# The combine stage of a two-layer model rebuilt: gate dots made with the expert rows, rotation and c_proj in one accumulation, loads three deep

## What was changed

Stage 2 forms x + xn + c_proj_b on POOL and the dot of abel with its half of mix_w (POOL product, ScalarE sum), and the vector rot @ mix_w (rwb). Stage 4 adds b2 as the expert rows leave PSUM and writes each row's dot with rwb as a 257th column. In stage 5 the gate comes from gathered dots; the mixed rows are already weighted by it, and c_proj and the rotation sum in one PSUM group. Buffers are three deep, the biases come from broadcast tiles, and sigmoid and the root are made from exp and ln. The removed code stands in the listing above; sizes and order of the new code:

```diff
+YW = D + 1
+DEEP = 3
...
+        sp.wait_ge(s_xr, n + 1)
+        sp.dma_start(rows(xr_d)[:, ds(n * TPC, TPC), :], X[:, ds(n * TPC, TPC), :]).then_inc(s_xrd, 16)
...
+    sp.dma_start(b2b[:, :, :], b2.rearrange("(a e) n -> a e n", a=1).broadcast_to([P, E, D])).then_inc(s_b, 16)
...
+        xr = X[:, n * TPC:(n + 1) * TPC, :]
+        po.link(pool.tensor_tensor(xr, xr, XN[:, n * TPC:(n + 1) * TPC, :], ALU.add))
+        pool.tensor_tensor(xr, xr, bpj[:, :, :].broadcast_to(BIG), ALU.add).then_inc(s_xr, 1)
+        pool.wait_ge(s_ac, n + 2)
+        pool.wait_ge(s_adot, n)
+        pool.tensor_tensor(abm, ABc[:, :, :], mixw[:, 0:1, :].broadcast_to(BIG), ALU.mult).then_inc(s_abm, 1)
...
+    def gather(c):
         for t in range(TPC):
             for k in range(TOPK):
+                i = c * TPC + t
+                pool.indirect_dma_start(yg[:, c % DEEP, t, k, :], None, ys_d[:, :],
+                                        bass.IndirectOffsetOnAxis(ap=slot[:, i, k:k + 1], axis=0)).then_inc(s_yg[c % DEEP], 16)
+    def base(c):
+        pool.wait_ge(s_abg, c + 1)
+        o = inx[:, c % DEEP, 2, :, :]
+        pool.tensor_tensor(o, o, inx[:, c % DEEP, 1, :, :], ALU.add).then_inc(s_base, 1)
+    def biased(c):
+        pool.wait_ge(s_x1c, c + 1)
+        if c > 1:
+            pool.wait_ge(s_co[c % 2], 16 * (c // 2))
+        pool.tensor_tensor(x1o[:, c % 2, :, :], x1c[:, :, :], tbb[:, :, :].broadcast_to(BIG), ALU.add).then_inc(s_x1b, 1)
+    for c in range(DEEP):
+        gather(c)
+    pool.wait_ge(s_tw, 4 * 16)
+    base(0)
+    base(1)
+    for c in range(NC):
+        biased(c)
+        if c + DEEP < NC:
+            pool.wait_ge(s_mo, c + 1)
+            alone(pool)
+            gather(c + DEEP)
+        if c + 2 < NC:
+            base(c + 2)
...
+    def abel_gate(n):
+        act.wait_ge(s_abm, n + 1)
+        for t in range(TPC):
+            i = n * TPC + t
+            ins = act.activation(abm[:, t, :], abm[:, t, :], ACT.Copy, accum_out=adot[:, i:i + 1])
+        ins.then_inc(s_adot, 1)
...
+    abel_gate(NC - 1)
+    act.wait_ge(s_rw, KD + 1)
+    act.activation(rwb[:, :], ps[:, 5, 0:D], ACT.Copy)
...
+    act.preload_act_table_set(LOGEXP)
...
+    def gate_exp(c):
+        act.wait_ge(s_gz, c + 1)
+        act.activation(ge[:, c % 2, :], gz[:, c % 2, 0, :], ACT.Exp, scale=-1.0).then_inc(s_ge, 1)
+    def weighted(c):
+        act.wait_ge(s_gw, c + 1)
+        if c > 1:
+            act.wait_ge(s_mop, c - 1)
+        for t in range(TPC):
+            ins = act.activation(mot[:, c % 2, t, :], yg[:, c % DEEP, t, 0, 0:D], ACT.Copy, scale=gw[:, c % 2, 0, t:t + 1])
+        ins.then_inc(s_mo0, 1)
+        act.wait_ge(s_ci[c % DEEP], c // DEEP * 48 + 48)
+        for t in range(TPC):
+            ab = inx[:, c % DEEP, 1, t, :]
+            ins = act.activation(ab, ab, ACT.Copy, scale=gm[:, c % 2, t:t + 1])
+        ins.then_inc(s_abg, 1)
...
+    def last_columns(c):
+        act.wait_ge(s_x1t, c + 1)
+        if c:
+            act.wait_ge(s_x1d, c * 16)
+            act.wait_ge(s_tout, c)
+        act.activation(x1T[:, :, :], ps[:, 6:8, :], ACT.Copy).then_inc(s_x1T, 1)
+    def deviation_1(c):
+        act.wait_ge(s_x1e, c + 1)
+        ac.link(act.activation(x1l[:, :], x1e[:, :], ACT.Ln))
+        act.activation(x1r[:, :], x1l[:, :], ACT.Exp, scale=-0.5).then_inc(s_x1r, 1)
+    for c in range(2):
+        gate_exp(c)
+        weighted(c)
+        if c == 0:
+            front_columns(0)
+    for c in range(NC):
+        if c:
+            last_columns(c - 1)
+        if c + 1 < NC:
             front_columns(c + 1)
...
+        deviation_1(c)
+        if c + 2 < NC:
+            gate_exp(c + 2)
+            weighted(c + 2)
+    last_columns(NC - 1)
...
-        dve.tensor_copy(yb[:, par, :], ps[:, 7, 0:D]).then_inc(s_yb, 1)
+        e = dve.value_load(eidi[0:1, ds(i, 1)], min_val=0, max_val=E - 1)
+        y = yb[:, par, 0:D]
+        dve.tensor_tensor(y, ps[:, 7, 0:D], b2b[:, ds(e, 1), :].rearrange("p a n -> p (a n)"), ALU.add).then_inc(s_yr, 1)
+        dve.wait_ge(s_yr, i + 2)
+        dv.link(dve.tensor_tensor(yp[:, :], y, rwb[:, :], ALU.mult))
+        dve.tensor_reduce(yb[:, par, D:YW], yp[:, :], AX.X, ALU.add).then_inc(s_yb, 1)
...
+    def gate_in(c):
+        dve.wait_ge(s_yg[c % DEEP], (c // DEEP + 1) * (16 * TPC * TOPK))
+        z = gz[:, c % 2, :, :]
+        dv.link(dve.tensor_tensor(z, yg[:, c % DEEP, :, :, D].rearrange("p t k -> p k t"), wt[:, :, c * TPC:(c + 1) * TPC], ALU.mult))
+        dv.link(dve.tensor_tensor(z[:, 0, :], z[:, 0, :], z[:, 1, :], ALU.add))
+        dve.scalar_tensor_tensor(out=z[:, 0, :], in0=z[:, 0, :], scalar=mixb[:, 0:1], in1=adot[:, c * TPC:(c + 1) * TPC],
+                                 op0=ALU.add, op1=ALU.add).then_inc(s_gz, 1)
+    def gate_out(c):
+        dve.wait_ge(s_ge, c + 1)
+        g, e = gm[:, c % 2, :], ge[:, c % 2, :]
+        if c > 1:
+            dve.wait_ge(s_abg, c - 1)
+        dv.link(dve.tensor_scalar(e, e, 1.0, None, ALU.add))
+        dv.link(dve.reciprocal(e, e))
+        dv.mark(dve.tensor_scalar(g, e, -1.0, 1.0, ALU.mult, ALU.add))
+        g2 = ge[:, c % 2:c % 2 + 1, :].broadcast_to([P, TOPK, TPC])
+        dv.link(dve.tensor_tensor(gw[:, c % 2, :, :], wt[:, :, c * TPC:(c + 1) * TPC], g2, ALU.mult))
+        dve.sem_inc(s_gw, 1)
+    def moe(c):
+        dve.wait_ge(s_mo0, c + 1)
         for t in range(TPC):
+            m = mot[:, c % 2, t, :]
+            ins = dve.scalar_tensor_tensor(out=m, in0=yg[:, c % DEEP, t, 1, 0:D], scalar=gw[:, c % 2, 1, t:t + 1],
+                                           in1=m, op0=ALU.mult, op1=ALU.add)
+        ins.then_inc(s_mo, 1)
+    def joined(c):
+        dve.wait_ge(s_acc, c + 1)
+        dve.wait_ge(s_base, c + 1)
+        if c:
+            dve.wait_ge(s_x1b, c)
+        dve.tensor_tensor(x1c[:, :, :], inx[:, c % DEEP, 2, :, :], ps[:, 4:6, :].rearrange("p k (t n) -> p (k t) n", n=D),
+                          ALU.add).then_inc(s_x1c, 1)
+        dve.wait_ge(s_x1c, c + 1)
         for t in range(TPC):
             dv.mark(dve.bn_stats(x1s[:, t, :], x1c[:, t, :]))
         dv.settle()
         for t in range(TPC):
             dv.mark(dve.bn_aggr(x1v[:, t, :], x1s[:, t, :]))
         dv.settle()
+        dve.tensor_scalar(x1e[:, :], x1v[:, :, 1], EPS, None, ALU.add).then_inc(s_x1e, 1)
...
+    def normed(c):
+        dve.wait_ge(s_x1r, c + 1)
+        dv.link(dve.tensor_tensor(x1q[:, :], x1r[:, :], x1r[:, :], ALU.mult))
+        dv.link(dve.tensor_tensor(x1q[:, :], x1q[:, :], x1e[:, :], ALU.mult))
+        dv.link(dve.tensor_scalar(x1q[:, :], x1q[:, :], -0.5, 1.5, ALU.mult, ALU.add))
+        dv.link(dve.tensor_tensor(x1q[:, :], x1q[:, :], x1r[:, :], ALU.mult))
+        if c:
+            dve.wait_ge(s_x1t, c)
         for t in range(TPC):
+            ins = dve.tensor_scalar(x1n[:, t, :], x1c[:, t, :], x1v[:, t, 0:1], x1q[:, t:t + 1], ALU.subtract, ALU.mult)
+            dv.mark(ins)
+        dv.settle()
+        dve.sem_inc(s_x1n, 1)
+    def residual(c):
+        dve.wait_ge(s_tout, c + 1)
+        dve.wait_ge(s_x1b, c + 1)
+        o = x1o[:, c % 2, :, :]
+        dve.tensor_tensor(o, o, ps[:, 6:8, :].rearrange("p k (t n) -> p (k t) n", n=D), ALU.add).then_inc(s_res, 1)
+    for c in range(2):
+        gate_in(c)
+        gate_out(c)
+        moe(c)
+    for c in range(NC):
+        joined(c)
+        if c + 2 < NC:
+            gate_in(c + 2)
+        normed(c)
+        if c + 2 < NC:
+            gate_out(c + 2)
+        if c:
+            residual(c - 1)
+        if c + 2 < NC:
+            moe(c + 2)
...
+    def front(c):
+        pe.wait_ge(s_ci[c % DEEP], c // DEEP * 48 + 48)
+        if c:
+            pe.wait_ge(s_atT, c)
         for t in range(TPC):
             for k in range(KD):
+                last = pe.transpose(ps[:, k, t * P:(t + 1) * P], inx[:, c % DEEP, 0, t, k * P:(k + 1) * P], idf[:, :])
+        last.then_inc(s_atp, 1)
+        pe.wait_ge(s_mo, c + 1)
+        if c:
+            pe.wait_ge(s_moT, c)
         for t in range(TPC):
+            for k in range(KD):
+                last = pe.transpose(ps[:, 2 + k, t * P:(t + 1) * P], mot[:, c % 2, t, k * P:(k + 1) * P], idf[:, :])
+        last.then_inc(s_mop, 1)
+    def project(c):
+        pe.wait_ge(s_atT, c + 1)
+        pe.wait_ge(s_moT, c + 1)
+        if c:
+            pe.wait_ge(s_x1c, c)
         for t in range(TPC):
             o = half(4 + t // 2, t % 2)
             for k in range(KD):
                 mm(o, atT[:, k, t * P:(t + 1) * P], wpj[:, k, :], k == 0, False)
+            for k in range(KD):
+                last = mm(o, moT[:, k, t * P:(t + 1) * P], rot[:, k, :], False, k == KD - 1)
+        last.then_inc(s_acc, 1)
...
+    def back(c):
+        pe.wait_ge(s_x1n, c + 1)
+        if c:
+            pe.wait_ge(s_res, c)
         for t in range(TPC):
             for k in range(KD):
+                last = pe.transpose(ps[:, 6 + k, t * P:(t + 1) * P], x1n[:, t, k * P:(k + 1) * P], idf[:, :])
```

(215 more changed lines are left out.)

106 lines of the change are left out of this document (30 added, 76 removed).

## The computation

```python
# B=2, S=2048 (T=4096 tokens), D=256, 8 experts, top 2, DF=1024; all float32
xn = layernorm(x)
attn = causal_attention(xn) @ c_proj_w + c_proj_b          # 16 heads
x2 = layernorm(xn) * ln_g + ln_b
abel = gelu(x2 @ abel_w + abel_b)
w, i = top2(x2 @ gate_w + gate_b); w = softmax(w)
moe = sum_k w[k] * (gelu(x2 @ w1[i[k]] + b1[i[k]]) @ w2[i[k]] + b2[i[k]])
rot = expm(gens[0]) @ expm(gens[1]) @ expm(gens[2])
nonabel = moe @ rot
g = sigmoid(concat([abel, nonabel]) @ mix_w + mix_b)       # one gate per token
x1 = x + attn + xn + abel * (1 - g) + nonabel * g
x1n = layernorm(x1)
out = x1 + mamba(x1n) + x1n @ (alpha * ternary(weight)).T + bias
```

## Where the time went without the edit

| what | value |
|---|---|
| median of 3 runs (lowest to highest) | 3610.33 us (3606.44 to 3613.36) |
| the profiled execution: its own time, its span | 3611.29 us, 3609.3 us |
| mean granted TensorE clock, share of full | 0.878 |
| busy: TensorE, VectorE, ScalarE, POOL | 3066.6, 2235.3, 1394.9, 1133.5 us |
| weight loads (beside the matmuls) | 1397.5 us |
| moved by DMA | 179.39 MB, mean 50 GB/s |

### Its profile

How to read it: one execution, slowest core, us unless ns; L and a number is a source line. 1 busy time by engine, 2 the same in 40 slices (tenths; PEclk the granted TensorE clock), 3 DMA queues, 4 the chain that set the end, 5 groups by cost and what they waited for, 6 DMA issues and landing times.

```text
span 3609.3 us, 45272 instructions
## 1 busy us (share of the span) xinstructions
PE 3066.6 (85%) x14238; PEld 1397.5 (39%) x14275; DVE 2235.3 (62%) x3020; ACT 1394.9 (39%) x2300; POOL 1133.5 (31%) x1343
## 2 busy tenths in 40 slices
PE   7994798888888888699999977777888888988867
PEld 5661233223322322466666645542222222222212
DVE  3576776676676670211211245543998999998997
ACT  2340265565556557122122111114444435445332
POOL 1001022112122122000000032312776767677675
PEclk9995699899898899899999967767898998988978
DMA  5357213313213200300001032310000000000000
GB/s 182 122 182 132 103 25 60 50 25 66 43 25 66 44 22 17 117 29 32 32 29 32 31 108 99 115 48 24 1 12 18 6 12 18 6 12 12 12 0 18
DMA packets 178759, 179.39 MB, mean 50 GB/s; under 512 B 50652, under 2 KB 155369, under 8 KB 178577
## 3 DMA queue, kind: packets, MB, share of 16 engines
q1 hardware_dynamic: 172432, 160.38, 17.2%
q0 software_dynamic: 6144, 16.79, 1.3%
HBM read 103.33 MB, written 73.79 MB: 49 GB/s over the span
## 4 chain that ended last, share of the span: by engine, by line
PE 60%; DVE 21%; issue 9%; ACT 5%; POOL 2%; DMA 2%; SPq 1%; another core or an unknown queue 0%; POOLq 0%; ACTq 0%; DVEq 0%; PEldq 0%
PE ps L1596 56%; DVE hh L1562 8%; DVE mp L1335 5%; DVE ps L1549 3%; PE ps L1799 2%; POOL Ch L869 2%; DMA ks<-qk_parts 1%; ACT Pt L966 1%; DVE te L1534 1%; DVE tl L1535 1%; DVE dt L1536 1%; SPq L515 0%; ACT dA L1114 0%; PE ps L1755 0%; PE ps L1781 0%
## 5 line engine op out<-in xcount | busy, mean ns | idle before, releaser
L1335 DVE TENSOR_REDUCE mp<-ps 128x1 f32<-128x1024 f32 (+7 forms) x768 | 669.6, 909 | 274.7 <-PE ps L1596 255.2
L966 ACT ACTIVATE Pt<-ps 128x512 f32<-128x512 f32 (+3 forms) x1280 | 612.1, 539 | 521.7 <-PE ps L1596 496.8
L869 POOL TENSOR_TENSOR Ch<-hh,Cb 128x1024 f32<-128x1024 f32 x256 | 603.4, 2357 | 83.1 <-DVE hh L1562 83.1
L1596 PE MATMUL ps<-ks,qs 96*128 96x512 bf16 (+3 forms) x1280 | 396.1, 383 | 120.8 <-DVE mp L1335 60.3
L1562 DVE TENSOR_TENSOR_SCAN hh<-dA,hst,ps 128x512 f32<-128x512 f32 x384 | 470.9, 1263 | 0.0
L1596 PE MATMUL ps<-dtx,pick 32*128 32x512 f32 x1024 | 327.3, 700 | 141.0 <-DVE hh L1562 140.4
L1114 ACT ACTIVATE dA<-ps 128x1024 f32<-128x1024 f32 x256 | 261.9, 1023 | 443.4 <-PE ps L1596 443.1
L1596 PE MATMUL ps<-qs,ks 99*128 99x512 bf16 (+3 forms) x1280 | 414.0, 370 | 18.8 <-ACT Pt L966 18.2
L750 POOL TENSOR_SCALAR_AFFINE_SELECT Pt<-Pt 128x128 f32<-128x128 f32 x512 | 147.7, 294 | 882.1 <-ACT Pt L966 871.5
L1596 PE MATMUL ps<-dt,WA 32*128 32x512 f32 x1024 | 329.3, 722 | 34.9 <-ACT dA L1114 34.8
L1549 DVE TENSOR_TENSOR ps<-ps,Bb 128x512 f32<-128x512 f32 x512 | 326.2, 683 | 44.6 <-PE ps L1596 44.4
(11 more groups left out here) (301 smaller groups left out, 3985.9 us busy)
## 6 DMA issues: line engine op xcount, KB each, us to landing
W<-in_L_ffn_w SPq DMA_DIRECT2D x16, 1024.0 KB, 11.9
qk_parts<-q SPq DMA_DIRECT2D x32, 384.0 KB, 2.9
qs<-qk_parts SPq DMA_DIRECT2D x96, 128.0 KB, 6.4
ks<-qk_parts SPq DMA_DIRECT2D x96, 128.0 KB, 9.0
expert_in<-zero SPq DMA_DIRECT2D x9, 1024.0 KB, 11.3
xg<-expert_in SPq DMA_DIRECT2D x72, 128.0 KB, 2.0
expert_out<-yb SPq DMA_DIRECT2D x72, 128.0 KB, 1.7
X<-in_L_attn_x SPq DMA_DIRECT2D x4, 1024.0 KB, 9.6
```

The costliest lines, as they stand in the source:

```text
L869: pool.tensor_tensor(Ch[:, k % 6, :, :], hh[:, k % HRING, :, :], Cb[:, par:par + 1, :].broadcast_to([P, 2, CH]), ALU.mult).then_inc(s_Ch, 1)
L966: act.activation(Pt[:, n % PRING, q0:CH], ps[:, 4 + n % SRING, q0:CH], ACT.Exp, scale=SCALE).then_inc(s_exp, 1)
L1335: dve.tensor_reduce(mp[:, qc, h, t % TPC, k0 // 1024:k0 // 1024 + 1], slot[:, 0:n], AX.X, ALU.max).then_inc(s_free, 1)
L1596: return pe.matmul(o, lhsT, rhs, start=start, stop=stop, **kw)
```

## On the chip

New time over old: 1.011, so slower.

The change made the kernel slower: 3648.96 us median of 7 runs (3642.48 to 3653.82) against 3609.04 us of 8 runs before (3601.32 to 3615.26), a ratio of 1.011 with a 95% interval of 1.0097 to 1.0124. The forecast was 3465 us, from 3425 to 3525. The profiled execution took 3644.64 us, its span 3642.9 us at a mean granted clock of 0.89.

A forecast was written before the change was run, and what follows sets the result against it. The prediction held that no engine is full in the combine stage and a chain through all of them paces it. 3610 - 153 (combine gain) + 8 (stage two and loads) gave about 3465 us, between 3425 and 3525.

The forecast's parts named there:

- The combine stage gains 153 us: Combine stage: cutting the chain through all engines takes it from about 340 us to 187 us, a gain of 153.
- A chunk of 512 tokens: Combine stage: 19 to 20 us a chunk after the change; seven periods of 19.5, plus 33 to fill and 17 to drain.
- The stage before: Combine stage before the change: eight chunks of 41.0 us with their fill, estimated at about 340 of 3,610 us.
- TensorE's own part of a chunk: Combine stage: matmuls 13.6 us plus transposes 3.4 us, 17 us, from four matmuls in 1.13 us.
- The clock: Combine stage: TensorE nearly gapless, so its granted clock should stay up, where it had been 0.71.
- The copy hT: Expert blocks: it ends 2.6 us before the matmuls that read it, so most of VectorE's added work hides.
- The strongest way to a slower kernel: Expert blocks: register load adds 3 us in each of 72, 216 us, ending near 3680 us; slower had chance 0.05.
- Stage two's POOL work and the broadcast loads: Stage two's added POOL work and more broadcast loads: should cost some 8 us together.

## Looking back

### Why the prediction was wrong

The kernel was forecast at 3465 us and took 3649, slower by 1.1% where a gain of 4% was forecast and a gain of any size given a chance of 0.93. The main cause is the order of one transfer queue in the expert stage. SyncE issues the load of a later block's rows behind the store of a block's result; the change made that result later, the load went late with it, and TensorE, which fills that stage, waited for the load in 69 of the 72 blocks. The stage went from 637.6 to 823.0 us. With nothing altered but the load put ahead of the store, it took 642.4 us and the kernel 3467.8. That this lies near the 3465 of the forecast is chance: the combine stage gave some 50 us more than forecast, and stages 1 and 2 lost some 42 us more.

1. *The combine stage gains 153 us.* Right in mechanism, too small: it went from 357.5 to 156.1 us, 201 us less. Two terms are mis-sized. A chunk of 512 tokens, of which seven periods count, was taken at 19.5 us for VectorE's delays beside POOL and measured at 15.3 us: 29 us. The stage before was taken at 340 us and measured at 357.5: 17 us. TensorE's own part of a chunk was worked out as 17 us, also too long: it took 0.28 us for a matmul instruction from a row of four, while sixteen as wide took 3.62 us in the expert stage, 0.23 each. By that the same sum gives 14, and TensorE was busy 13.2 of 15 us. The clock did stay up, at 1.00 in the steady stretch where it had been 0.71.

2. *The copy hT (the transposed activations for an expert block's second layer) ends 2.6 us before TensorE needs it, so most of VectorE's new work per block hides.* This is the step that failed. The number is right, and in the run with the load moved ahead hT did end 1.3 us before its matmuls. But hT was not the only thing behind the lengthened result. The store waited for it too, and behind the store the load, which had landed only some 0.9 us ahead of its use in the kernel before. The change sent the load off 1.74 us later (3.45 us after the block's last matmul, not 1.71) and it took 0.7 us longer to land. The wait for it came to 86.5 us over the stage. Another 33 us of idle time ahead of the matmuls that read hT came with it, and these matmuls took 32 us longer; the granted clock of a stretch of 400 us was 0.97, with TensorE busy 336.9 us of it, where it had been 1.00 with TensorE busy 398.8. With the load moved ahead all three were gone.

3. *The strongest way to a slower kernel is VectorE's register load of a block's expert number, with 3 us over the slack in each block and 216 us in all.* The size was near (185 us), the path another. With the register load alone moved to where VectorE is idle, 84 us returned; with the rows alone lengthened from 1028 to 1056 bytes, 75 us. Neither is the whole; each only lets the load leave or land sooner. Reordering the queue gave 181 us with the register load and the row length left as they were. The product and the sum were not tried alone.

4. *Stage two's POOL work and the broadcast loads cost some 8 us.* Stages 1 and 2 lost 50.8 us. The work was counted as work beside idle engines; what counted was when it ran. Three POOL operations in a row drew out VectorE's four x2h (the second norm) from 1.38 to 7.03 us and left TensorE idle for 5.5 us a chunk. With the two residual sums held back until x2h had run and nothing taken away, stages 1 and 2 took 308.8 us, 6.3 above the kernel before, and the kernel 3607.8. That is near the 8 us of the forecast, but not for its reason: the product still ran beside x2h, which took 2.91 us, and a chunk 18.2 us where it had taken 17.07.

With both orders mended the kernel takes 3423.7 us, 0.9485 of the kernel before: the gain of the combine stage less some 14 us (6.6 in stages 1 and 2, 7.8 in the expert stage).

### What to carry to other kernels

When an operation off the critical path grows, follow everything that stands behind it in order, the transfers of a queue among them, and take the smallest slack, not that of the first reader one thinks of. Where a queue alternates stores that wait for a result with loads that wait for nothing late, issue the load first. Work given to an idle engine has a place as well as a length: look which operations of its neighbours will overlap it.

### What the runs showed of the hardware

**POOL and VectorE.** Beside POOL's sums and products, VectorE's x2h (a tensor_scalar from SBUF to SBUF) took 7.03 us for four instructions, where it takes 1.38 alone, and 2.91 when one POOL operation overlapped. In the combine stage x1c, a sum with one input in PSUM, took its usual 1.22 us (from 2358.26) while POOL sums ran (2354.36 to 2359.03). The Trainium skill, "SBUF — State Buffer", section "Who interferes with whom", says that a tensor_scalar in a two-port mode and a POOL instruction exclude each other for a whole instruction; the trace agrees as far as it goes: one x2h took 2.18 us by the median (0.41 in the kernel before), nearly as long as a POOL operation (2.34 to 2.39), the last ended 0.47 us after POOL's last, and POOL's own operations were no longer than without x2h beside them (2.36). In which mode x2h ran no run shows.

**A register load behind a wait.** With it the result started 1.04 us after the matmul that it waited for, with the load moved ahead of the wait 0.31 us (1911.81 to 1912.12). The Trainium skill, "DMA: Bandwidth & Descriptors", section "Latency and other measured facts", puts a tensor load at a floor of about 600 ns. The trace does not agree: it records the register load as a TENSOR_LOAD of 0.31 us by the median (72 of them), half of that. The 0.73 us saved are more than this one record; register operations and a check of 0.26 us stand around it.

**Row length.** Stores of 128 rows landed in 1.7 us at 1024 bytes a row, 2.5 us at 1028 and 1.8 us at 1056. A load of unchanged 1024-byte rows issued behind them landed in 2.0, 2.7 and 2.1 us. Why 1028 bytes are slower no run shows; the longer row also shifts where each row starts.
